# Linear attention and a gated feed-forward layer: k and x1 transposed by VectorE in 32 by 32 blocks and by scratch transfers

**Profiler page.** The page is one execution under the profiler, slowest core; times in us unless marked ns, Lnnn a source line. Parts: engine busy times, 40 slices in busy tenths (PEclk is TensorE's granted clock), DMA queues, the critical chain, the costliest instruction groups (busy, mean ns, idle before and its releaser), DMA issues.

```text
span 1581.0 us, 23465 instructions; the slowest of 8 cores (1576.5 to 1581.0 us)
## 1 busy us (share of the span) xinstructions
PE 1549.6 (98%) x9154; PEld 726.8 (46%) x9154; DVE 429.1 (27%) x801; ACT 376.0 (24%) x581; POOL 175.8 (11%) x159
## 2 busy tenths in 40 slices
PE   5899999999999999999999999999999999999997
PEld 2344555545554554444444444444444444444443
DVE  1334434344444432122112112212112111212111
ACT  1132332323222243121112113112112112112111
POOL 2122222321211120010000000000000000000001
PEclk9999999999999999999999999999999999999999
DMA  9968776763311372511011011011012002002001
GB/s 141 174 136 161 145 143 131 151 124 94 105 55 54 101 247 94 180 67 40 1 67 41 1 60 47 1 41 67 1 40 68 0 21 87 1 8 74 0 1 54
DMA packets 38891, 119.49 MB, mean 76 GB/s; under 512 B 3840, under 2 KB 3840, under 8 KB 37760
## 3 DMA queue, kind: packets, MB, share of 16 engines
q1 hardware_dynamic: 28992, 81.81, 15.3%
q0 software_dynamic: 9792, 36.18, 14.7%
HBM read 120.59 MB, written 48.23 MB: 107 GB/s over the span
## 4 chain that ended last, share of the span: by engine, by line
PE 96%; DMA 3%; POOL 1%; ACT 0%; issue 0%; DVE 0%; POOLq 0%; DVEq 0%; ACTq 0%
PE ps L334 21%; PE ps L207 21%; PE ps L221 21%; PE ps L174 13%; PE ps L185 7%; PE ps L293 7%; DMA wv_bf<-wv 3%; PE ps L243 1%; PE ps L257 1%; PE ps L264 1%; PE ps L304 1%; PE ps L313 1%; PE ps L282 1%; POOL wqk_bf L595 0%; ACT sqs L525 0%
## 5 line engine op out<-in xcount | busy, mean ns | idle before, releaser
L221 PE MATMUL ps<-x_fm,wgu 128*128 128x512 bf16 x1536 | 362.9, 379 | 1.0 <-DVE h_fm L396 1.0
L207 PE MATMUL ps<-x_fm,wgu 128*128 128x512 bf16 x1536 | 362.9, 379 | 0.0
L334 PE MATMUL ps<-wd_bf,h_fm 128*128 128x512 bf16 x1536 | 332.8, 379 | 0.0
L396 DVE TENSOR_TENSOR h_fm<-silu_s,ps 128x512 bf16<-128x512 bf16 x192 | 132.1, 688 | 500.6 <-PE ps L221 467.0
L174 PE MATMUL ps<-x_fm,wqk_bf 128*128 128x512 bf16 x1024 | 242.8, 383 | 16.7 <-DMA wqk_bf<-wqk 16.6
L334 PEld LDWEIGHTS ps<-wd_bf,h_fm 128*128 128x128 bf16 x1536 | 150.3, 98 | 181.2
L207 PEld LDWEIGHTS ps<-x_fm,wgu 128*128 128x128 bf16 x1536 | 149.8, 98 | 180.2
L221 PEld LDWEIGHTS ps<-x_fm,wgu 128*128 128x128 bf16 x1536 | 149.6, 98 | 180.1 <-issue 1.4
L512 ACT ACTIVATE silu_s<-ps 128x512 bf16<-128x512 f32 x192 | 114.6, 597 | 480.2 <-PE ps L207 480.0
L525 ACT ACTIVATE sqs<-h1f 128x1024 bf16<-128x1024 f32 x64 | 67.5, 1054 | 375.0 <-DVE h1f L432 297.1
L174 PEld LDWEIGHTS ps<-x_fm,wqk_bf 128*128 128x128 bf16 x1024 | 94.0, 98 | 122.0 <-issue 20.6
(11 more groups left out here) (52 smaller groups left out, 557.7 us busy)
## 6 DMA issues: line engine op xcount, KB each, us to landing
xr<-x SPq DMA_DIRECT2D x32, 512.0 KB, 3.9
out<-h1f SPq DMA_DIRECT2D x32, 512.0 KB, 2.6
x_fm<-xT POOLq DMA_DIRECT2D x8, 1024.0 KB, 11.8
x1t_scr<-x_tm SPq DMA_DIRECT2D x32, 256.0 KB, 2.4
x1f_scr<-x1f SPq DMA_DIRECT2D x32, 256.0 KB, 3.2
wgu_scr<-wgu POOLq DMA_DIRECT2D x16, 512.0 KB, 8.6
x_fm<-x1f_scr SPq DMA_DIRECT2D x8, 1024.0 KB, 6.0
wgu<-wgu_scr SPq DMA_DIRECT2D x4, 2048.0 KB, 13.9
```

Source lines behind the costliest of these rows:

```text
L207: ins = e.matmul(ps[:, b, :], pairs[hc // 4][:, 0, kc, (hc % 4) * P:(hc % 4 + 1) * P], x1_fm[:, f % 2, :, kc, :], start=(kc == 0), stop=(k ...
L221: ins = e.matmul(ps[:, b, :], pairs[hc // 4][:, 1, kc, (hc % 4) * P:(hc % 4 + 1) * P], x1_fm[:, f % 2, :, kc, :], start=(kc == 0), stop=(k ...
L334: ins = e.matmul(ps[:, b + n2, :], h_fm[:, hc, cc * P:(cc + 1) * P], wd[:, hc, n2 * 512:(n2 + 1) * 512], start=(hc == 0), stop=(hc == H3C ...
L396: e.tensor_tensor(h_fm[:, hc, :], silu_s[:, n % 2, :], ps[:, gu_bank(f, hc) + 1, :], ALU.mult).then_inc(sem["h"], 1)
```

**Old kernel.**

- median of three runs: 1583.89 us
- the profiled execution, its time: 1582.62 us
- its span on the slowest core: 1581.0 us
- PE busy (matmul): 1549.6 us, 98%
- VectorE / ScalarE / GpSimd busy: 429.1 / 376.0 / 175.8 us
- chain of waits: PE 96%, DMA 3%, POOL 1%
- TensorE transposes of k, of x1 in that chain: 1%, 1%
- DMA packets, bytes: 38,891, 119.49 MB
- granted clock, the eight cores: 0.996 to 0.998

**Task.**

```python
# x: 16 x 2048 x 1024
def attn(x):                                   # 16 heads of 64, no softmax
    q, k, v = split(x @ Wqkv_w.T + Wqkv_b)
    scores = einsum('bhld,bhmd->bhlm', q, k / 8)
    y = einsum('bhlm,bhmd->bhld', scores * causal, v)
    return merge(y) @ out_w.T + out_b
def ffn(x):                                    # int32 weights / 127, hidden 3072
    h = silu(x @ wg.T) * (x @ wu.T)
    return h @ wd.T
x = layernorm(x + attn(x))                     # this is x1
x = layernorm(x + ffn(x))
```

**Patch.** For chunks 2 to 30 (without 15, whose state isn't needed) VectorE turns k in blocks of 32 by 32 inside the partitions (`turn_k`). One transfer stores the turned blocks to a scratch, four load them back with the blocks in place, and ScalarE copies them into `k_tm`. TensorE transposes k of chunks 0 and 1 only. For x1, VectorE turns the normalised tile (`turn_x1`) in place of the eviction from PSUM, the store to scratch is as large as before, and the load of a feed-forward tile is four transfers with rows of 512 B. The gate and up weights are laid out to match, on the host; the matmul's x1 operand is then 16 pieces of 32 columns in place of 4 of 128. ScalarE's pass for k moves from behind `fill(G, 2)` to behind `fill(G, 4)`. The scratch for software transfers goes from 8192 to 4096 bytes.

```diff
+def k_turned(t):
+    return t - 1 - (t + 1) // 16
...
-    nc = bass.Bass("TRN2", target_bir_lowering=False, dynamic_dma_scratch_size=8192)
+    nc = bass.Bass("TRN2", target_bir_lowering=False, dynamic_dma_scratch_size=4096)
...
-    x1_fm = put("x1_fm", [P, 2, 4, DC, P], BF16, base)
+    x1_fm = put("x1_fm", [P, 2, 16, DC, 32], BF16, base)
...
# TensorE
-                if more:
-                    k_transposes(G + 1)
+                if G == 0:
+                    k_transposes(1)
                 fill(G, 3)
                 out_projection(G)
                 fill(G, 4)
-                if G > 0:
-                    x1_transposes(G - 1)
                 fill(G, 5)
...
# VectorE
-            def x1_evacuation(G):
-                e.wait_ge(sem["x1T"], G + 1)
+            def turn_x1(G):
+                e.wait_ge(sem["ln"], G + 1)
                 if G > 1:
                     e.wait_ge(sem["fm%d" % (G % 2)], 16 * (G // 2))
-                e.tensor_copy(x1f[:, G % 2, :], tr).then_inc(sem["x1ev"], 1)
+                e.transpose(x1y[:, G % 2, :], x1_tm[:, G % 2, :]).then_inc(sem["x1y"], 1)
+
+            def turn_k(t):
+                T, c = t // 4, t % 4
+                if c == 0:
+                    e.wait_ge(sem["kev"], 8 * T + 8)
+                if t > 2:
+                    e.wait_ge(sem["ks"], 16 * (k_turned(t) - 1))
+                e.transpose(kz[:].rearrange("p (j f b) -> p j f b", j=4, b=32),
+                            qk[T % 2][:, 8:16, c * P:(c + 1) * P].rearrange("p f (j a) -> p j f a", a=32),
+                            ).then_inc(sem["kz"], 1)
...
                 fill(G, 4)
                 moments(G)
                 if G > 0:
-                    x1_evacuation(G - 1)
+                    turn_x1(G - 1)
                 reciprocal(G)
                 fill(G, 5)
+                if G + 2 < CHUNKS and G % 16 != 13:
+                    turn_k(G + 2)
...
# ScalarE
             def k_tokens(G):
-                e.wait_ge(sem["kT"], G + 1)
-                e.activation(k_tm[:, G % 2, :], tr, AF.Copy).then_inc(sem["ktev"], 1)
+                if G < 2:
+                    e.wait_ge(sem["kT"], G + 1)
+                    e.activation(k_tm[:, G, :], tr, AF.Copy).then_inc(sem["ktev"], 1)
+                else:
+                    e.wait_ge(sem["kt"], 64 * k_turned(G))
+                    e.wait_ge(sem["S"], s_evacs(G - 1))
+                    e.activation(k_tm[:, G % 2, :].rearrange("p (f i b) -> p f i b", i=4, b=32),
+                                 kl[:].rearrange("p i (f b) -> p f i b", b=32),
+                                 AF.Copy).then_inc(sem["ktev"], 1)
...
                 fill(G, 2)
-                if G + 1 < CHUNKS:
-                    k_tokens(G + 1)
+                if G == 0:
+                    k_tokens(1)
                 fill(G, 4)
+                if 0 < G < CHUNKS - 1 and G % 16 != 14:
+                    k_tokens(G + 1)
                 square(G)
                 root(G)
...
# SyncE
+            def store_k(t):
+                e.wait_ge(sem["kz"], k_turned(t))
+                e.dma_start(out=kz_scr[t % 2].rearrange("i a j n -> (i a) (j n)"), in_=kz[:]).then_inc(sem["ks"], 16)
+
+            def load_k(t):
+                e.wait_ge(sem["ks"], 16 * k_turned(t))
+                if t > 2:
+                    e.wait_ge(sem["ktev"], 1 + k_turned(t))
+                for j in range(4):
+                    e.dma_start(out=kl[32 * j:32 * j + 32, :, :],
+                                in_=kz_scr[t % 2, :, :, j, :].rearrange("i a n -> a i n")).then_inc(sem["kt"], 16)
...
-                e.dma_start(out=x1_fm[:, f % 2, :, :, :].rearrange("p s k t -> p s (k t)"),
-                            in_=x1f_scr[4 * f:4 * f + 4].rearrange("s p n -> p s n"),
-                            ).then_inc(sem["lf%d" % (f % 2)], 16)
+                for j in range(4):
+                    e.dma_start(out=x1_fm[32 * j:32 * j + 32, f % 2, :, :, :].rearrange("p c k a -> p c (k a)"),
+                                in_=x1y_scr[16 * f:16 * f + 16, :, j, :].rearrange("c b n -> b c n"),
+                                ).then_inc(sem["lf%d" % (f % 2)], 16)
...
             for G in range(CHUNKS):
+                if 0 < G < CHUNKS - 1 and G % 16 != 14:
+                    store_k(G + 1)
+                    load_k(G + 1)
...
                 store_x1(G)
                 if G > 0:
-                    store_x1f(G - 1)
+                    store_x1y(G - 1)
```

More of the change, by code:

```diff
@@ L32 @@
 SEMAPHORES = (
-    "const", "cols", "vb", "ob", "wo0", "wo1", "xf0", "xf1", "xr0", "xr1", "tm0", "tm1", "fm0", "fm1",
+    "const", "cols", "vb", "ob", "wo0", "wo1", "xf0", "xf1", "xr0", "xr1", "ks", "kt", "tm0", "tm1", "fm0", "fm1",
     "wqk0", "wqk1", "wqk2", "wqk3", "wqk4", "wqk5", "wqk6", "wqk7", "wv0", "wv1",
@@ L38 @@
     "lf0", "lf1", "lt0", "lt1", "lt2", "lt3", "out0", "out1", "out2",
-    "proj", "kev", "qev", "vev", "kscale", "sc", "mask", "y", "yev", "S", "Sev", "kT", "ktev",
-    "op", "xob", "res", "sq", "mean", "var", "sqrt", "rstd", "ln", "x1T", "x1ev",
+    "proj", "kev", "qev", "vev", "kscale", "sc", "mask", "y", "yev", "S", "Sev", "kT", "ktev", "kz",
+    "op", "xob", "res", "sq", "mean", "var", "sqrt", "rstd", "ln", "x1y",
     "g", "u", "silu", "h", "dn",
@@ L86, in build_core_program @@
     x1t_scr = nc.dram_tensor("x1t_scr", [CHUNKS, P, D], BF16, kind="Internal").ap()
-    x1f_scr = nc.dram_tensor("x1f_scr", [CHUNKS, P, D], BF16, kind="Internal").ap()
+    x1y_scr = nc.dram_tensor("x1y_scr", [CHUNKS * 4, 32, 4, 256], BF16, kind="Internal").ap()
+    kz_scr = nc.dram_tensor("kz_scr", [2, 4, 32, 4, 256], BF16, kind="Internal").ap()
     probe = nc.alloc_sbuf_tensor("_base_probe", [P, 4], F32)
@@ L120, in build_core_program @@
     y_fm, _ = at("y_fm", [P, DC, P], BF16)
-    x1f, _ = at("x1f", [P, 2, D], BF16)
+    x1y, _ = at("x1y", [P, 2, D], BF16)
     S_sb, _ = at("S_sb", [P, 512], BF16)
@@ L134, in build_core_program @@
     x1_tm, _ = at("x1_tm", [P, 2, D], BF16)
+    kl, _ = at("kl", [P, 4, 256], BF16)
+    kz, _ = at("kz", [P, D], BF16)
     silu_s, _ = at("silu_s", [P, 2, 512], BF16)
@@ L192, in gate @@
                 if hc == 0:
-                    e.wait_ge(sem["lf%d" % (f % 2)], 16 * (f // 2 + 1))
+                    e.wait_ge(sem["lf%d" % (f % 2)], 64 * (f // 2 + 1))
                 if f == 0 and hc % 4 == 0:
@@ L273, in update_state @@
                     return
-                e.wait_ge(sem["ktev"], G + 1)
+                e.wait_ge(sem["ktev"], G + 1 - G // 16)
                 if g == 0:
@@ L297, in k_transposes @@
             def k_transposes(G):
[L298 to L302, removed]
+                if G == 0:
+                    e.wait_ge(sem["kev"], 8)
+                else:
+                    e.wait_ge(sem["ktev"], G)
                 for fc in range(DC):
-                    ins = e.transpose(tr[:, fc * P:(fc + 1) * P], qk[T % 2][:, 8 + fc, c * P:(c + 1) * P], ident[:])
+                    ins = e.transpose(tr[:, fc * P:(fc + 1) * P], qk[0][:, 8 + fc, G * P:(G + 1) * P], ident[:])
                 ins.then_inc(sem["kT"], 1)
-            def x1_transposes(G):
-                e.wait_ge(sem["ln"], G + 1)
-                e.wait_ge(sem["ktev"], min(G + 3, CHUNKS))
-                if G > 0:
[L311 to L314, removed]
             def down(f, cc):
@@ L325, in down @@
                 else:
-                    e.wait_ge(sem["x1ev"], CHUNKS)
                     e.wait_ge(sem["Sev"], s_evacs(CHUNKS - 1))
@@ L369, in _ @@
                 up(0, hc)
-                if hc == 13:
-                    x1_transposes(CHUNKS - 1)
             for f in range(TILES):
@@ L490, in _ @@
                     if f == 0 and hc == 13:
-                        x1_evacuation(CHUNKS - 1)
+                        turn_x1(CHUNKS - 1)
                     if f > 0 and hc == 1:
@@ L503, in k_evacuation @@
                 e.wait_ge(sem["proj"], 24 * T + 2 * i + 1)
+                if T > 1 and i == 0:
+                    e.wait_ge(sem["kz"], k_turned(4 * T - 5))
                 e.activation(qk[T % 2][:, 8 + i, :], ps[:, 0, :], AF.Identity, bias=cols[:, 8 + i:9 + i],
@@ L549, in _ @@
                 fill(G, 2)
-                if G + 1 < CHUNKS:
+                if G == 0:
+                    k_tokens(1)
+                fill(G, 4)
+                if 0 < G < CHUNKS - 1 and G % 16 != 14:
                     k_tokens(G + 1)
-                fill(G, 4)
                 square(G)
@@ L639, in _ @@
                     e.wait_ge(sem["tm%d" % (G % 2)], 16 * (G // 2))
-                    e.wait_ge(sem["x1T"], G - 1)
+                    e.wait_ge(sem["x1y"], G - 1)
                 normalise(G, x1_tm[:, G % 2, :])
@@ L654, in store_x1, with store_x1y @@
                 e.dma_start(out=x1t_scr[G], in_=x1_tm[:, G % 2, :]).then_inc(sem["tm%d" % (G % 2)], 16)
-            def store_x1f(G):
-                e.wait_ge(sem["x1ev"], G + 1)
```

(11 more changed lines are left out.)

**Outcome.** The edit cost 4.0% of the run time.

The changed kernel takes 1645.95 us (median of four, 1640.91 to 1649.82) against 1583.42 us; the ratio is 1.0398, with a 95% interval of 1.0384 to 1.0413. Every core is slower (spans 1623.9 to 1646.8 us), and all 63 us are lost in the attention stage: the last chunk's residual add starts at 680.7 us on the slowest core, at 614.0 us before.

A forecast was written before the change was run, and what follows sets the result against it. The prediction took TensorE to bound the kernel in the attention stage, as everywhere. Its terms, -28 us saved, +10 us waiting and about +6 us for the transfer loop, gave -12 us: 1572 us, range 1555 to 1598.

The forecast's parts named there:

- Removing 62 sets of transposes from TensorE, 27.6 us: Attention stage: 30 of 32 sets for k and all 32 for x1 leave TensorE's path, about 62 x 0.445 = 27.6 us.
- VectorE's turns of 1,024 elements at 1.2 us: VectorE turns 1,024 elements twice a chunk, estimated at 1.2 us each, like its other full-rate pass over 1,024 elements.
- Ten us of TensorE waiting for evictions that the turns and the later copy delay: In about 14 of 32 chunks, a q eviction 1 to 1.5 us later costs TensorE 0.5 to 1 us, some 10 together.
- The loop of the transfers at 15 to 19 us, worth about 6 us: Chunk-to-chunk loop through k's store and loads: 13 us where DMA is quiet, 15 to 19 beside weight conversion; about 6 us lost.
- The strongest way to the other side: Small loads queue behind the conversion's packets; the loop takes 19 us in 14 chunks; with waits elsewhere, about 1600 us.

**Why the prediction was wrong.**

**The main cause.** The changed kernel is slower because k of 28 chunks now makes a round trip through HBM, and this trip lands late beside the bulk transfers that run in the attention stage; TensorE then waits for it, and for what ScalarE, VectorE and SyncE do in order behind it. With the store and the loads of k left out, VectorE's turns kept, and ScalarE's copy kept but reading a constant, the kernel takes 1560.34 us; with them it takes 1645.95 us. The trip costs 86 us, and the change had about 23 us to give. In the attention stage TensorE waits 44.1 us for k itself and 26.9 us for VectorE, whose work stands behind ScalarE's square, which stands behind the copy of k; without the trip it waits 2.7 us for such work.

**Removing 62 sets of transposes from TensorE, 27.6 us: the mechanism was right, the size was slightly high.** With x1 alone turned by VectorE the kernel took 1568.91 us against 1583.93 us before, 15.0 us for 32 sets, 0.47 us a set. Turning k as well, with nothing to wait for, gave 1560.34 us, another 8.6 us where 30 sets were to give 13.4 us. Most of the missing 5 us is waiting: TensorE was idle for 3.7 us between the first residual add and the last, for 0.3 us with x1 alone. What it waits for is VectorE and, once, ScalarE; that the added turn makes these late is likely, but wasn't tried apart.

**VectorE's turns of 1,024 elements at 1.2 us: right.** They took 1.25 and 1.23 us. The Trainium skill, page "VectorE: DVE Perf Modes", section "The three transpose paths", gives 390 ns for a 128 by 128 bf16 transpose on TensorE and 311 ns on VectorE, there in blocks of 32 by 32 only. In this kernel eight TensorE transposes held the stream up for 0.45 us, 56 ns each, and eight blocks of 128 by 128 in one turn took 1.25 us on VectorE, 156 ns each. Here the measurements decide: the transposes were cheap where they stood.

**Ten us of TensorE waiting for evictions that the turns and the later copy delay: too high.** Without the transfers of k TensorE waited 5.3 us for other engines in the whole kernel. The evictions come late, as was said, but mostly within their slack.

**The loop of the transfers at 15 to 19 us, worth about 6 us: this step failed.** The order of the loop was right: normalise, store, loads, copy, square, normalise. Its size was an estimate from durations and from a 256 KB store that landed in 4.0 us (median) before. In the changed kernel the loads of k landed after a median of 7.1 us in the conversion stage and 17.8 us at worst, so a turn of the loop took 29.2 us, and the next one 19.5 us. The 13 chunk distances from chunk 4 to chunk 17 come to 264 us, 20.3 us each in place of 17.2 us; without the transfers of k they come to 213 us. So this stage lost 52 us to the trip. A chain of this kind pays for the late ones in full and gets nothing back from the early ones, since a chunk without any wait still takes TensorE about 16.3 us; a median is the wrong number for it.

**The stages that were left out.** The price was put on 14 chunks with conversions. But chunks 1 and 2 took 27.9 and 27.0 us, beside two loads of 2 MB of gate and up weights that GpSimd issued at 89.0 and 116.8 us, and chunk 29 took 28.0 us. There SyncE issues three loads of 2 MB and a tile's load of x1, which held it for 15.9 us, and then the store of k, which landed after 7.8 us where the median of the span is 2.5 us. Against the kernel without the transfers of k, chunks 1 and 2 lost 22 us, chunk 3, where the conversions begin, 7 us, and chunk 29 11 us. The forecast had no term for chunks 1, 2 and 29. That those loads delay k there is read from their place in time.

**The clock.** The 31 chunk distances come to 599.6 us in the changed kernel and 508.1 us without the transfers of k, 91.5 us apart. TensorE's idle time in these stretches is 75.1 and 3.7 us, so 20 us of the difference are not waiting. They are slower matmuls: the same 3,907 took 524.5 us in one and 504.5 us in the other, at a mean granted clock of 0.93 and 1.00. These stand behind waits: a group of eight took 3.57 us right behind waits of 7.16 and 2.63 us, and 1.89 us in the undisturbed stage, about twice as long, which is also the ratio of the clock's two levels (1.2 and 2.4 GHz). The granted clock was 0.66 on average from 420 to 435 us, where TensorE was busy for 6.74 of 15 us, against 1.00 from 510 to 525 us. The prediction had no term for it.

**The strongest way to the other side was the right one, and too mild.** It had the small loads of k queue behind the conversion, at 19 us a chunk and 1600 us. Three runs weigh its parts. With only 6 of 28 conversions left, the same loads landed in 2.3 us (median) in place of 7.1 us and the kernel took 1607.74 us, 38 us less. With the square put ahead of the copy, so that a late load no longer holds up the square and the layer norm behind it, it took 1616.91 us, 29 us less, and TensorE still waited 43.0 us for k. With k loaded in 2 KB pieces it took 1627.52 us, 18 us less (two runs, 12 us apart). By these runs the traffic of others comes first, the order of the engines' work second, the small pieces third; the parts overlap and don't add up. With the copy freed from the load, but the store and the loads still made, it took 1580.01 us: the store then landed late and held VectorE. The Trainium skill, page "DMA: Bandwidth & Descriptors", section "Issuing engines are not separate DMA queues", says that transfers issued by SyncE and GpSimd run on the same 16 engines and interleave. The trace agrees: with most of GpSimd's conversions left out, SyncE's loads of k went from 7.1 to 2.3 us.

**What stays open.** How the late landings divide between the packets of the conversion and those of the tile loads wasn't tried apart. The long chunks came about every fourth, where both are issued. With the conversion away, the tile loads alone left chunks of 16.5 to 20.8 us there. Nor was the loss of chunks 1, 2 and 29, 33 us of the 92 between the two kernels' distances, tried by leaving out the weight loads beside them.

**What to carry to other kernels.**

A transfer that TensorE needs every chunk must be priced by its latest landing while everything else is in flight, not by its median and not by its share of bandwidth; and a round trip that each chunk starts only after the last one's result turns every late landing into time. Before work is moved off a bound engine onto transfers, ask what the in-order engines do behind the wait: here a copy that waited for k held up the square, the layer norm and the next store. The half of the change whose result isn't needed for hundreds of microseconds (x1, read back in the feed-forward part) kept its whole gain.

**What the runs showed of the hardware.**

TensorE's matmuls didn't mind an operand in 16 pieces of 32 columns in place of 4 of 128: the 1,536 gate matmuls took 362.9 us before and after (the lines L207 and L215 of the two pages).

The issue itself can hold an engine. The load of x1 for a feed-forward tile, four transfers of 512 B pieces issued behind 6 MB of weight loads, kept SyncE 15.91 us at issuing; before, as one transfer of 2 KB pieces, 1.28 us. The timeline of the changed kernel, SyncE:

```profile
615.24 2.12 SPq L712 DMA_DIRECT2D wgu<-wgu_scr  x3
617.56 15.91 SPq L699 DMA_DIRECT2D x_fm<-x1y_scr  x4
633.57 2.70 SPq L668 DMA_DIRECT2D xr<-x  x1
...
637.60 0.40 SPq L676 DMA_DIRECT2D kz_scr<-kz  x1
645.52 1.74 SPq L683 DMA_DIRECT2D kl<-kz_scr  x4
```

The store of x1 and the store of k that stand behind it in SyncE's order waited for that, and the chunk took 28.0 us. With the transfers of k left out, SyncE was held as long (15.92 us) and the chunk took 16.8 us: the hold costs only where something behind it is needed at once. Whether the number of pieces or the bytes ahead make it was not tried apart.
